# Thirty-two small matmuls ahead of a TensorE program whose loop is long

### What is the reference?

```python
def attn(x, context, Wq, Wkv, Wout, bout):
    q = einsum('oc,bcn->bon', Wq, x)
    k, v = split(einsum('oc,bcm->bom', Wkv, context), 2, axis=1)
    q, k, v = split_heads(q), split_heads(k), split_heads(v)
    a = softmax(einsum('bhdi,bhdj->bhij', q, k), axis=-1)
    out = einsum('bhij,bhdj->bhid', a, v)
    return einsum('oc,bcn->bon', Wout, merge_heads(out)) + bout[None, :, None]

def ffn(x, gate_w, up_w, down_w, gate_s, up_s, down_s):
    g = einsum('th,ih->ti', x, gate_w) * gate_s
    u = einsum('th,ih->ti', x, up_w) * up_s
    return einsum('ti,hi->th', silu(g) * u, down_w) * down_s

x = x + attn(layernorm(x), ctx, ...)
x = x + ffn(layernorm(x), ...)
```

### What was edited?

PE waits for the identity and then multiplies it 32 times with its own first 32 columns, into a bank that the first item overwrites. All of PE's later program stands behind these instructions. Nothing else differs.

```diff
 FIRST_FULL = 6
+WARM, WARM_N = 32, 32
...
+            pe.wait_ge(const_done, 1)
+            for _ in range(WARM):
+                mm(bank(0)[:, 0:WARM_N], ident[:], ident[:, 0:WARM_N], start=True, stop=True)
             pe.wait_ge(memset_done, 2)
             walk(pe, 0, turn)
```

### What does the profiler show before the change?

How to read it: one execution, slowest core, us unless ns; L and a number is a source line. 1 busy time by engine, 2 the same in 40 slices (tenths; PEclk the granted TensorE clock), 3 DMA queues, 4 the chain that set the end, 5 groups by cost and what they waited for, 6 DMA issues and landing times.

```text
span 948.8 us, 32482 instructions
## 1 busy us (share of the span) xinstructions
PE 851.5 (90%) x12458; PEld 669.3 (71%) x12458; DVE 753.5 (79%) x1279; ACT 759.1 (80%) x1036; POOL 765.9 (81%) x586
## 2 busy tenths in 40 slices
PE   5778999999999797997979979799797997999996
PEld 3346777777777685776767767577675776787785
DVE  6888988888988587786878858778597786888855
ACT  4579999998899598796978959779597795998882
POOL 3179998988999689696996969959699696999992
PEclk9989999999999899998989979899799998999999
DMA  7524434333433144331443414433144331443300
GB/s 172 143 59 111 107 93 118 96 85 85 113 100 99 48 107 108 78 90 49 107 108 79 107 31 107 108 79 102 35 107 108 79 99 39 107 107 85 96 8 18
DMA packets 68223, 84.94 MB, mean 90 GB/s; under 512 B 13104, under 2 KB 39088, under 8 KB 68080
## 3 DMA queue, kind: packets, MB, share of 16 engines
q1 hardware_dynamic: 65136, 81.30, 34.2%
q10 hardware_dynamic: 2944, 1.45, 0.6%
HBM read 15.60 MB, written 4.19 MB: 21 GB/s over the span
## 4 chain that ended last, share of the span: by engine, by line
PE 60%; issue 11%; DVE 10%; POOL 7%; ACT 6%; DMA 3%; SPq 2%; DVEq 0%; ACTq 0%; POOLq 0%
PE duo L708 9%; PE duo L825 9%; PE duo L709 9%; PE duo L836 6%; PE duo L720 5%; POOL p_lo L1185 5%; PE duo L738 4%; PE duo L740 4%; PE duo L739 4%; DVE nmax L1028 3%; PE duo L784 3%; ACT p_f L883 2%; PE duo L761 2%; PE duo L778 2%; ACT kk_hi L853 1%
## 5 line engine op out<-in xcount | busy, mean ns | idle before, releaser
L1185 POOL TENSOR_TENSOR p_lo<-p_f,p_hi 128x1024 f16<-128x1024 f32 x256 | 542.4, 2135 | 74.3 <-ACT p_hi L853 74.3
L1028 DVE TENSOR_REDUCE nmax<-duo 128x4 f16<-128x1024 f32 x256 | 308.0, 1220 | 53.6 <-PE duo L720 52.5
L883 ACT ACTIVATE p_f<-duo 128x1024 f32<-128x1024 f32 x256 | 252.1, 1029 | 23.6 <-PE duo L709 13.9
L853 ACT ACTIVATE p_hi<-p_f 128x1024 f16<-128x1024 f32 x256 | 265.1, 1059 | 0.6
L708 PE MATMUL duo<-xc,km 128*128 128x256 f16 x1024 | 239.2, 275 | 4.2 <-DMA km<-kk_lo 1.0
L709 PE MATMUL duo<-xc,km 72*128 72x256 f16 x1024 | 238.7, 274 | 0.0
L738 PE MATMUL duo<-g_hi,p_hi 128*128 128x65 f16 x2048 | 199.0, 195 | 1.4 <-POOL p_lo L1185 1.0
L739 PE MATMUL duo<-g_lo,p_hi 128*128 128x64 f16 x2048 | 198.8, 193 | 0.0
L740 PE MATMUL duo<-g_hi,p_lo 128*128 128x65 f16 x2048 | 198.6, 194 | 0.0
L738 PEld LDWEIGHTS duo<-g_hi,p_hi 128*128 128x128 f16 x2048 | 187.3, 98 | 4.0 <-issue 1.4
L739 PEld LDWEIGHTS duo<-g_lo,p_hi 128*128 128x128 f16 x2048 | 186.9, 99 | 0.8
(11 more groups left out here) (94 smaller groups left out, 1462.1 us busy)
## 6 DMA issues: line engine op xcount, KB each, us to landing
km<-kk_hi SPq DMA_DIRECT2D x128, 256.0 KB, 3.9
km<-kk_lo SPq DMA_DIRECT2D x128, 128.0 KB, 2.5
xc<-stage SPq DMA_DIRECT2D x64, 128.0 KB, 2.4
x_in<-in_x_dram SPq DMA_DIRECT2D x32, 128.0 KB, 2.2
c_in<-in_ctx_dram SPq DMA_DIRECT2D x32, 128.0 KB, 3.0
x_pair<-in_x_dram SPq DMA_DIRECT2D x32, 128.0 KB, 2.2
xc<-stage SPq DMA_DIRECT2D x64, 64.0 KB, 2.1
out_dram<-late SPq DMA_DIRECT2D x32, 128.0 KB, 2.4
```

Source lines behind the costliest of these rows:

```text
L853: return nc.scalar.activation(o, i, ACT.Copy)
L883: nc.scalar.activation(p_f[:, e.off % 2, u].rearrange("p h n -> p (h n)"), in_bank("s", e, u), ACT.Exp).then_inc(done["exp"], 1)
L1028: V.tensor_reduce(nmax[:, e.off % 2, it, 4 * odd:4 * odd + 4], in_bank("mx", e, it, odd).rearrange("p (h n) -> p h n", n=N), AX_X, ALU.max ...
L1185: G.tensor_tensor(row(p_lo[:, e.off % 2, u]), row(p_f[:, e.off % 2, u]), row(p_hi[:, e.off % 2, u]), ALU.subtract).then_inc(done["p_lo"], 1)
```

### How long did it take before?

| what | value |
|---|---|
| time, median of 3 runs | 945.95 us (945.73 to 946.46) |
| the profiled execution's own time | 950.58 us |
| span in its profile | 948.8 us |
| mean granted TensorE clock | 0.959 of full |
| PE busy | 851.5 us (90%), 12458 matmuls |
| PE weight loads busy | 669.3 us (71%), 12458 |
| DVE / ACT / POOL busy | 753.5 / 759.1 / 765.9 us (79 / 80 / 81%) |
| the chain that ended last | PE 60%, issue 11%, DVE 10%, POOL 7%, ACT 6% |
| instruction queue q8 | 125 packets, 2.05 MB |

### Did it help?

Change in run time: -7.1%.

| | before | after |
|---|---|---|
| time, median | 946.21 us (945.73 to 953.19, 4 runs) | 880.22 us (879.63 to 882.57, 4 runs) |
| ratio | | 0.9291, 95% interval 0.9245 to 0.9338 |
| span in its profile | 948.8 us | 877.8 us |
| mean granted clock | 0.959 | 0.993 |

A forecast was written before the change was run, and what follows sets the result against it. PE was taken to set the pace in the steady loop. From 945.95 us, 18.5 us of gaps and slow clock came off and 1 us for the start was added: 928.5 us, range 922 to 939.

The forecast's parts named there:

- the count of 128 instructions: In the added fp32 matmuls at PE's start: 32 products should be 64 weight loads and 64 matmuls, 128 instructions.
- The first gap stays: At each return to the loop's head, PE's first stop, 3.25 us at the return read, remains; only the second goes.
- 18.6 us of second gaps: At the nine returns to the loop's head, the stop after five matmuls goes: 9 x 2.07 = 18.6 us saved.
- 0.2 us per return of slow clock: After the gap at each return, the slow matmul pace ends a little sooner, saving perhaps 0.2 us more per return.
- a tenth off: From the loop's saving, a tenth is taken off for POOL and DVE becoming the limit at places, leaving about 18.5 us.
- The start: Ahead of PE's first item, the added passes delay the start; keys wait for a DMA until 19.53 us; charged 1 us.
- at twice the clock the later ones cost half: In the 64 added passes at the start, 14.6 us at 0.23 us each, later passes cost half at twice the clock.
- The rival named: Second gap follows the returns wherever the head is; added passes stay slow, delaying keys 5 us: 951 us; slower given 0.07.

### Why was the prediction wrong?

**The main cause.** Before, PE stood still twice at each of the nine returns to its loop's head, 50.8 us in 18 gaps, because it had to load the loop's code again. After the change it doesn't. The instruction queue moved 125 packets before and 45 after. Before, nine packets of 16.4 KB moved in every iteration; after, none between 305 and 774 us, while the loop ran. What decides is where the loop's body ends, in blocks of 256 instructions counted from the one that holds its head. Before, it ended 94 instructions into the eighth block; the change moved everything by 128 instructions, and it ended in the seventh. The reloads had cost 50.8 us of gaps and 21.2 us of slow clock behind them.

Both ends of the loop were moved alone. With the loop's end moved back by 128 instructions (64 matmuls of the body left out) and its head left in place the kernel took 872.1 us with 44 packets; with the head where the change put it and the end moved on by 128 instructions (64 small matmuls added to the body) it took 946.4 us with 126.

| where the loop ends | returns with a gap | packets | time | the kernel before beside it |
|---|---|---|---|---|
| seventh block (body shortened, head as before) | 0 of 9 | 44 | 872.1 us (one run) | 949.3 us |
| seventh block (the change) | 0 of 9 | 45 | 880.22 us | 946.21 us |
| seventh block (same shift by 64 small fp16 matmuls) | 0 of 9 | 45 | 875.88 us | 949.3 us |
| 22 instructions into the eighth | 6 of 9 | 99 | 905.95 us (one run) | 947.23 us |
| 50 into the eighth | 9 of 9 | 126 | 934.76 us (one run) | 947.23 us |
| 94 into the eighth (before) | 9 of 9 | 125 | 946.21 us | |
| 94 into the eighth (moved by a whole block) | 9 of 9 | 126 | 950.77 us | 949.3 us |
| 94 into the eighth (body lengthened, head as after) | 9 of 9 | 126 | 946.4 us (one run) | 949.3 us |

The step between is the ninth block, the one behind the loop's last. In the profiles of these eight kernels there are 72 returns. At the 42 with a gap, a packet of instructions had started 0.1 to 4.4 us ahead of the stop, and the next one, the head's, started as the stop began or within 0.9 us of it. At the 30 without a gap the last packet lay at least 7.2 us back. So once PE has asked for the ninth block, the first is gone. That the one overwrites the other is inferred from this; no record shows it directly.

The Trainium skill, "Runtime: NRT & Kernel Launch", section "Instruction fetch mechanics", says that instructions come in 16 KiB blocks of 256, that PE holds 2048 of them, and that a taken branch to code outside what is held has to fetch before it goes on. By those figures PE holds eight blocks, and the traces agree: 16.4 KB and 255 records per packet, a loop in seven blocks, with the eighth fetched ahead, that returns without a load, and none that does so after the ninth was asked for. The same section describes the window as two pages; for PE these runs contradict that.

**What held.** The loop was PE-bound: nearly all that the gaps gave back reached the end, and an iteration went from 59.2 to 51.2 us with PE busy for 50.43. The gaps were a matter of instruction supply, paired because the head stood five matmuls ahead of a block's end; the count of 128 instructions was right; and a head in mid-block does remove the second gap where code is reloaded, as the kernel with the lengthened body showed (9 gaps in place of 18).

**The step that failed: "The first gap stays".** Of the two gaps at each return the prediction read the first as the load of the head's block and the second as that of the next one, and let only the second go. It took it that a jump always has to fetch the head's block, and asked only how far the head stands from that block's end. It never asked whether the whole body could still be held at the jump. The evidence lay in the same count that it used for the block's size: 125 packets of 256 instructions are 32,000, and the 12458 matmuls and as many weight loads that PE executed are 24,916 with all repeats of the loop. Code must have been loaded more than once, and counting the loop's own instructions, 1642 or 6.4 blocks, would have shown that what came again and again, up to nine packets per return, was the whole loop and the block behind it.

**The sums.** Forecast were 18.6 us of second gaps and 0.2 us per return of slow clock, a tenth off. The second gaps were taken from one return, 9 x 2.07 us; over the nine returns they sum to 22.1 us and the first ones to 28.6 us. What went is all of it, 50.8 us. With the gaps went the slow clock: the 48 gate and up products after a return took 5.04 us on average over the nine returns before (4.68 to 5.49 us), at a granted clock of 0.50 for most of that time, against 48 x 0.056 = 2.7 us at a granted clock of 1.00 (18 of them took 1.01 us). That is 2.35 us per return, 21.2 us for nine. The prediction had 0.2 us per return, because it left the first gap in place, and the clock fell there. Gaps and clock make 72.0 us, and the loop bears it out: nine times 59.2 - 51.2 us. Less the 4.7 us of delayed start that is 67.3 us; measured 66.0. The tenth taken off for POOL and DVE wasn't needed.

**The start.** It was charged at 1 us and cost 4.7 by the first keys; the same shift made with 64 small fp16 matmuls was 4.3 us faster than the change by the timed runs and 3.0 us by the profiles. The step that failed was "at twice the clock the later ones cost half": the 64 fp32 passes took 13.86 us, 0.217 us each, although the profile shows a granted clock of 1.00 there. The prediction took the 0.23 us per pass of PE's first item as the pace of a slow clock that the added passes would lift. They lifted nothing: behind them that item took 3.67 us, as before (3.65 us), at the same granted clock of 1.00.

**The rival named.** The way to the other side had two halves. That the added passes delay the keys by 5 us came true (4.7 us); that the second gap follows the returns wherever the head stands did not.

### What carries over to other kernels?

Before explaining a gap that only "issue" ends at a loop's head, look at the packets of the instruction queue: if they keep moving while the loop repeats, its code is loaded again, here nine blocks and 8.0 us (5.6 of gaps, 2.35 of slow clock) per return. Count the loop's instructions from the trace and not from the program, since most waits take no place of their own. In these runs a TensorE loop that ended in its seventh block of 256 instructions never reloaded, and one that ended 50 or more instructions into its eighth always did. So a loop of the size of this one, 1642 instructions, is worth moving until it lies in seven blocks: with its head 5 matmuls ahead of a block's end it did so once it was 64 matmuls shorter, and the unshortened one did when it was moved by cheap instructions placed where the engine waits anyway. 64 small fp16 matmuls in front of the first DMA's arrival gave 875.88 us where 32 fp32 ones gave 880.22 us. As an estimate from 7 x 256 = 1792, a longer loop can't be placed so at all. Such a gain hangs on alignment: any later edit ahead of or inside the loop can lose it, so look at the packets after each one.

### What did the runs show of the hardware that I had not expected?

- A return loads either nothing or nine blocks: 45 + 9 x 6 = 99 packets at six missed returns, and 125 or 126 at nine. One missed return doesn't bring on the next: with the loop's end 22 instructions into the eighth block the nine returns of one execution were mixed. At its three returns without a gap the eighth block's own packet had started 7.2 to 7.7 us before the jump, at three of those with one 9.4 to 10.0 us; the other three with a gap each followed a return without one, and the ninth block was the only one loaded in their iteration. Why the eighth came late is open.
- The second stop isn't of fixed length. Before it was 2.06 to 2.90 us five matmuls behind the head; it was 0.56 us at two returns 41 matmuls behind, 0.15 to 1.38 us 27 behind, and not there with the head in mid-block (116). Where it shows, the next block is there 2.8 to 3.6 us after the restart (for example 0.71 + 2.07 = 2.8 and 2.46 + 0.56 = 3.0 at two of the returns), whatever PE does meanwhile.
- The 16 fp32 passes of PE's first item took 3.65 us before, 3.67 us behind the change's 64 fp32 passes and behind 64 small fp16 matmuls, and 2.00 us behind 128 small fp16 matmuls, all with a granted clock of 1.00 in the profile. No run here tells why.
